# Cross-attention of two heads per core: job order of the first head, row-tiled folds, values first in the opening

## The chip, the cores and the metric

The kernel runs on the eight cores of one Trainium2 chip. Each core does two of the sixteen heads, for all 128 batches, and no core talks to another. The metric is the device time of one execution in microseconds, that is the time of the slowest core; three timed executions of the kernel before gave 212.98, 213.79 and 216.29 us.

## The reference

With 64 positions in x, 128 in h (64 of the context, then x), 16 heads of depth 64 and 128 model columns:

```
q = (x @ w_q).reshape(b, nh, seg_len, d)
k = (h @ w_k).reshape(b, nh, total, d)
v = (h @ w_v).reshape(b, nh, total, d)
r = (R[-total:] @ w_r).reshape(1, nh, total, d)
ac = jnp.einsum('bhid,bhjd->bhij', q + u1, k)
bd = jnp.einsum('bhid,bhjd->bhij', q + u2, r)     # then shifted by query position
s = jnp.where(causal, ac + bd, 0.0) / d ** 0.5    # zeros become -inf
att = (softmax(s) * att_mask @ v).reshape(b, seg_len, nh * d)
y = att @ mlp_w + x                               # then layer norm with gamma and beta
```

The reshape takes no transpose: a head is 4 rows of x (8 rows of h) times all 1024 weight columns, and these make its 64 queries (128 keys).

## The kernel before

Each core runs three blocks of 16 (the first: 11) numbered **slots**. `PROLOGUE` (block -1, slots 11 to 21) prepares head 0. `BODY` (block 0, slots 6 to 21) does head 0's attention and prepares head 1 beside it. `LAST` (block 1) does head 1's attention. Slots 16 to 21 of a block already start the next head's attention.

**Attention** works on 16 groups of 4 batch pairs. In slot i, TensorE makes the scores of group i (16 products of 64x64 tiles), then the value products of group i-4, then, after half of the slot's jobs, the transposes of group i-3. VectorE adds the position part to the scores (`prob<-psum,pos_in`), marks and reduces them. POOL makes the shift, ScalarE the exponentials (four a slot) and the copies of transposed probabilities and results (`probT`, `att`).

**Jobs** prepare the next head. A job makes its products in one of four PSUM banks, taken in turn, and one engine (two for tokens and folds) copies them out; TensorE may start a job only when the job four places before it is copied. The kinds:

- `tokens` (3): transposes of x and h, split by ScalarE into a high half and by VectorE into a low half;
- `fold` (4): the query weights times the position vectors, one full-height product per two weight blocks, also split in two;
- `pos` (16): the position scores from folds and x; VectorE copies them into one of four `pos_out` buffers, and SP stores 256 KB to `pos_dram`;
- `val` (16): values, copied by ScalarE (in the prologue every second by VectorE, `val_dve`) into one of eight `val_out` buffers and stored, 256 KB each;
- `key` (8 per half of the batches) and `query` (4 per half; two on VectorE, two, `query_act`, on ScalarE). After a half's last query both engines swap the halves of the queries (`swap_queries`, `qT<-qT`);
- `part` (two at slot 12, two at slot 20): output products of a half, 128 rows on 64x64 tiles.

Products of `pos`, `val`, `key` and `query` are of three rows (high by high, low by high, high by low), at lines 928 to 930. The operators of a value product are the token halves and the value weights' halves; the low halves of the three weights are made on POOL at setup, one after another.

The order of jobs is written out by lists of jobs that `spread` hands to ranges of slots; every engine then walks the same slots, and each waits for the others by counters. SP is one queue in program order: it issues loads and stores with waits in it. In each slot it issues the reload of the positions two groups ahead (`pos_in`, 256 KB), that of the values for two slots later (`val_in`, 256 KB), and the stores of the slot's jobs. At slot 14 (`LOAD_SLOT`) it first waits for all 16 position stores, at slot 18 for all 16 value stores, as the next head's reloads begin there. The residual rows of x (`y<-in_x`, four loads of 64 KB) are issued in slots 8 and 9, the next head's tokens at slot 14 of the prologue.

## Time and profile before

| | us |
|---|---|
| median of three timed executions | 213.79 (212.98 to 216.29) |
| the profiled execution | 214.91 |
| its span on the slowest core, 5 | 213.1 |
| spans of all cores | 200.9 to 213.1 |
| busy on core 5: TensorE, ScalarE, VectorE, POOL | 180.3, 138.5, 131.9, 57.3 |

Core 5 by slots, from the starts of its score products: the prologue's setup and jobs to 48.4 us (slot 16), slots 16 to 21 to 77.7, the first head's slots 6 and 7 to 86.7, slots 8 to 13 to 130.9, slots 14 and 15 to 137.4, slots 16 and 17 to 148.1, slots 18 to 21 to 169.4, then the second head's attention and the output. Start times in the rows are microseconds from the start of the span; PE is TensorE's products, PEld its weight loads, DVE VectorE, ACT ScalarE, SPq the queue of SyncE. Rows of a product overlap those that follow, so the distance between starts tells the pace. What stands in square brackets at a row's end is the idle time of its engine before it and who ended it.

### The profile page before, as it was taken

Reading aid. Unit: us, or ns where it says so; the run is one execution under the profiler, and the core shown is the slowest. Engines: PE = TensorE matmul, PEld = TensorE weight load, DVE = VectorE, ACT = ScalarE, POOL = GpSimd, SP = SyncE. Lnnn points to the kernel's source line nnn. Section 1 sums busy time; section 2 is a strip of 40 time slices with the busy share of each in tenths; the row PEclk is TensorE's granted clock in tenths of the full one; section 3 lists DMA queues with packets and bytes.
Section 4 is the critical chain, followed back from the end, with each engine's and each line's share of the span. In section 5 each row is a group of like instructions: output and inputs, shape, how many; then the busy total and the mean of one; then the engine's idle time right before and its main releaser. Section 6 shows DMA issues by size and latency. Waiting matters only on the chain.

```text
span 213.1 us, 6757 instructions; the slowest of 8 cores (200.9 to 213.1 us)
## 1 busy us (share of the span) xinstructions
PE 180.3 (85%) x2680; PEld 147.8 (69%) x2680; DVE 131.9 (62%) x263; ACT 138.5 (65%) x422; POOL 57.3 (27%) x114
## 2 busy tenths in 40 slices
PE   7939999979697699999499999969969959979870
PEld 6838888856485478888378987657859647767660
DVE  1107477763859858867266569534970679887474
ACT  2108821673369999977704299939983999979810
POOL 2004080000004522503201212522240245555611
PEclk9999999999699999999958999969999999999999
DMA  4999088769957982378986637689789366965210
GB/s 117 176 284 180 17 301 324 220 217 302 284 180 204 226 208 59 115 209 219 325 261 196 170 127 220 192 223 271 204 199 223 92 137 171 234 148 120 64 52 25
DMA packets 65435, 39.94 MB, mean 187 GB/s; under 512 B 35436, under 2 KB 56188, under 8 KB 65404
## 3 DMA queue, kind: packets, MB, share of 16 engines
q1 hardware_dynamic: 65404, 39.51, 68.6%
q8 instruction: 22, 0.36, 0.8%
q14 instruction: 9, 0.07, 0.3%
HBM read 22.19 MB, written 17.30 MB: 185 GB/s over the span
## 4 chain that ended last, share of the span: by engine, by line
PE 54%; ACT 16%; DMA 11%; issue 8%; DVE 4%; SPq 4%; POOL 1%; POOLq 0%; DVEq 0%; ACTq 0%
PE psum L928 10%; PE psum L929 8%; PE psum L930 8%; ACT prob L661 7%; PE psum L1069 6%; PE psum L1094 6%; DMA kT<-in_w_q 5%; PE psum L1082 4%; DMA pos_dram<-pos_out 4%; PE psum L952 3%; PE psum L1020 3%; ACT qT L634 3%; ACT qT L622 2%; DMA pos_in<-pos_dram 2%; ACT probT L642 2%
## 5 line engine op out<-in xcount | busy, mean ns | idle before, releaser
L661 ACT ACTIVATE prob<-prob,shift 128x128 f32<-128x128 f32 x128 | 49.7, 397 | 0.4 <-POOL shift L566 0.3
L857 DVE TENSOR_TENSOR prob<-psum,pos_in 128x512 f32<-128x512 f32 x32 | 22.1, 691 | 23.8 <-PE psum L1069 20.4
L559 POOL TENSOR_TENSOR prob<-prob,weight 128x512 f32<-128x512 f32 x32 | 33.3, 1040 | 2.5
L1094 PE MATMUL psum<-probT,val_in 128*64 128x64 f32 x512 | 23.0, 234 | 8.7 <-issue 5.2
L626 ACT ACTIVATE kT<-psum 128x512 f32<-128x512 f32 x32 | 18.6, 594 | 16.9 <-PE psum L930 16.3
L554 POOL TENSOR_TENSOR weight<-inverse,mask_i 128x4 f32<-128x4 f32 x32 | 6.4, 199 | 84.9 <-DVE inverse L874 84.9
L1094 PEld LDWEIGHTS psum<-probT,val_in 128*64 128x64 f32 x512 | 18.4, 142 | 12.5 <-issue 7.6
L777 DVE TENSOR_TENSOR pos_out<-psum,u2r 128x320 f32<-128x320 f32 (+3 forms) x32 | 18.4, 589 | 13.0 <-PE psum L930 6.8
L1069 PEld LDWEIGHTS psum<-kT,qT 64*64 64x64 f32 x1024 | 18.6, 139 | 10.1 <-issue 9.4
L661 ACT ACTIVATION_READ_ACCUMULATOR prob<-prob,shift 128x1 f32 x128 | 25.0, 195 | 0.0
L1082 PE MATMUL psum<-ident,prob 128*128 128x128 f32 x128 | 20.1, 281 | 4.8 <-ACT probT L642 4.8
L642 ACT ACTIVATE probT<-psum 128x512 f32<-128x512 f32 x32 | 19.0, 595 | 6.6 <-PE psum L1082 6.5
L1069 PE MATMUL psum<-kT,qT 64*64 64x64 f32 x1024 | 23.1, 230 | 0.0
L862 DVE SCALAR_TENSOR_TENSOR prob<-prob 128x512 f32<-128x512 f32 x32 | 22.1, 692 | 1.1
L868 DVE TENSOR_REDUCE least<-prob 128x4 f32<-128x512 f32 x32 | 21.9, 686 | 0.1
L1082 PEld LDWEIGHTS psum<-ident,prob 128*128 128x128 f32 x128 | 15.0, 143 | 8.1 <-issue 5.1
L615 ACT ACTIVATE val_out<-psum 128x512 f32<-128x512 f32 x24 | 14.3, 598 | 8.5 <-PE psum L930 8.0
L653 ACT ACTIVATE att<-psum 128x256 f32<-128x256 f32 x32 | 12.1, 378 | 11.5 <-PE psum L1094 11.4
L928 PE MATMUL psum<-hT_hi,wk_hi 128*128 128x512 f32 x32 | 14.8, 462 | 2.3 <-DVE val_out L789 2.2
L928 PE MATMUL psum<-wv_hi,hT_hi 128*128 128x512 f32 x32 | 15.1, 471 | 1.8 <-ACT val_out L615 1.4
L622 ACT ACTIVATE qT<-psum,u1s 64x512 f32<-64x512 f32 x16 | 11.1, 691 | 7.6 <-PE psum L930 7.2
L928 PE MATMUL psum<-fold_hi,xT_hi 128*128 128x320 f32 (+3 forms) x32 | 12.8, 400 | 3.1 <-DVE pos_out L777 3.1
(97 smaller groups left out, 347.2 us busy)
## 6 DMA issues: line engine op xcount, KB each, us to landing
pos_dram<-pos_out SPq DMA_DIRECT2D x32, 256.0 KB, 2.8
val_dram<-val_out SPq DMA_DIRECT2D x32, 256.0 KB, 4.7
pos_in<-pos_dram SPq DMA_DIRECT2D x32, 256.0 KB, 5.1
val_in<-val_dram SPq DMA_DIRECT2D x32, 256.0 KB, 5.2
h_tok<-in_h SPq DMA_DIRECT2D x2, 512.0 KB, 7.6
mlp<-in_mlp_w SPq DMA_DIRECT2D x2, 512.0 KB, 13.8
x_tok<-in_x SPq DMA_DIRECT2D x2, 256.0 KB, 3.6
att<-in_w_r SPq DMA_DIRECT2D x1, 512.0 KB, 5.2
```

The costliest lines, as they stand in the source:

```text
L559: nc.gpsimd.tensor_tensor(p, p, weight[:, g % 4, :].unsqueeze(2).to_broadcast([128, GP, TOT]), ALU.mult).then_inc(prob_done, 1)
L626: last = nc.scalar.activation(key_cols(g, c), ps.rearrange("k (t b) -> k b t", t=HR), ACT.Copy)
L642: nc.scalar.activation(probT[g % 2][:, :, :], transposed_bank(n, g).rearrange("j (p i) -> j p i", p=GP), ACT.Copy).then_inc(probT_done, 1)
L661: last_exp = nc.scalar.activation(e, e, ACT.Exp, bias=shift[:, g % 4, p:p + 1], scale=EXP_SCALE, accum_out=total[:, g % 4, p:p + 1])
L777: last = nc.vector.tensor_tensor(pos_out[k % 4][:, :].rearrange("b (a j) -> b a j", j=TOT)[:, :, 0:w], ps[:, 0:4 * w].rearrange("b (a j) - ...
L857: nc.vector.tensor_tensor(by_half(s), score_banks.rearrange("k e (r c) -> k e r c", c=NC), by_half(pos_in[g % 4][:, :]), ALU.add).then_inc ...
L862: nc.vector.scalar_tensor_tensor(out=s, in0=s, scalar=0.0, in1=s, op0=ALU.is_equal, op1=ALU.subtract).then_inc(scores_marked, 1)
L868: nc.vector.tensor_reduce(least[:, g % 4, :], s3, AX.X, ALU.min).then_inc(least_done, 1)
L928: nc.tensor.matmul(dst, lhs[0], rhs[0], start=True, stop=False)
L1069: last_mm = nc.tensor.matmul(score_cols(z, e, k), pair_queries(half, e, z, p), pair_keys(half, e, z, p), start=True, stop=True)
L1082: last_mm = nc.tensor.transpose(transposed_bank(n, g)[:, 128 * k:128 * (k + 1)], prob[g % 4][:, TOT * k:TOT * (k + 1)], ident[:, :])
L1094: last_mm = nc.tensor.matmul(values_bank(n, g)[HALF * z:HALF * (z + 1), SEG * k:SEG * (k + 1)], val_in[g % 4][:, 2 * k + z, :], probT[g % ...
```

## The change

- **Opening.** Four value jobs stand beside the folds in slot 12 where four key jobs stood. All eight key jobs stand between the position jobs of slot 13. In slot 14 two value jobs stand between the query jobs, and two more in slot 15; before, slot 14 had four queries and four values, slot 15 four values. To fit, w_v is loaded before w_k, VectorE makes the value weights' high half and ScalarE the key weights', and POOL's low halves come in the order values, keys, queries.
- **Folds.** A pair of fold jobs is made together, as eight products of half height (64 rows, 128 columns), each half in the bank of its own job, so that the even half of the columns is one job and the odd half the other. TensorE waits for both banks. The copies write the same places through a strided view.
- **First head.** Slots 6 and 7 take ten jobs (before eight), slots 8 to 13 take 28 (before 35), 14 and 15 eight (before four), 16 and 17 eight, of which three are queries and keys of the second half (before four values), 18 to 21 nine (before twelve); the output products are not counted here. The first value job stands right behind the first two token jobs.
- **Residual rows** are loaded in slots 6 and 7 instead of 8 and 9, in both heads.

The diff, cut to its core:

```diff
--- before.py
+++ after.py
@@ -58,4 +58,5 @@
     KEYS = [[job for c in range(NC) for job in ([(query_kind(c), (g, c))] if c < QUERIES else []) + [("key", (g, c))]] for g in range(2)]
-    LATE_VALUES = 8
-    EARLY_VALUES, MID_VALUES = 4, 8
+    START_VALUES, MID_VALUES_BODY, END_VALUES = 3, 5, 3
+    MID_KEYS, NEXT_KEYS = 7, 3
+    MID_VALUES = 8
@@ -78,10 +79,7 @@
         slots[SETUP] += TOKENS[2:]
-        slots[SETUP + 1] += TOKENS[:2] + FOLD[:2] + first[:1] + FOLD[2:3] + first[1:2] + FOLD[3:] + first[2:at_start]
-        rest = first[at_start:]
-        for k, job in enumerate(POS):
-            slots[SETUP + 2].append(job)
-            if k % 4 == 3 and rest:
-                slots[SETUP + 2].append(rest.pop(0))
-        slots[SETUP + 3] += rest + values[:EARLY_VALUES]
-        slots[SETUP + 4] += values[EARLY_VALUES:MID_VALUES]
+        slots[SETUP + 1] += TOKENS[:2] + FOLD[:2] + values[:1] + FOLD[2:] + values[1:at_start]
+        keys, queries, more = first[:NC], first[NC:], values[at_start:MID_VALUES]
+        slots[SETUP + 2] += mixed(POS, keys, 2)
+        slots[SETUP + 3] += queries[:1] + more[:1] + queries[1:2] + more[1:2] + queries[2:]
+        slots[SETUP + 4] += more[2:]
         spread(slots, values[MID_VALUES:], range(GROUPS, GROUPS + VALUE_LAG))
@@ -117,9 +115,14 @@
         if not last:
-            start = TOKENS + FOLD[:2] + VAL[:1] + FOLD[2:3] + VAL[1:2] + FOLD[3:] + VAL[2:5]
-            early = VAL[5:len(VAL) - LATE_VALUES]
-            others = sum(([a, b] for a, b in zip(KEYS[0], early)), []) + KEYS[0][len(early):]
-            spread(slots, start[:8], range(FIRST, FIRST + 2))
-            spread(slots, start[8:] + mixed(POS, others, 5), range(FIRST + 2, LOAD_SLOT))
-            spread(slots, VAL[len(VAL) - LATE_VALUES:], range(LOAD_SLOT, GROUPS + VALUE_LAG))
-            spread(slots, KEYS[1], range(GROUPS + VALUE_LAG, FIRST + GROUPS))
+            start = TOKENS[:2] + VAL[:1] + FOLD[:2] + VAL[1:2] + TOKENS[2:] + FOLD[2:] + VAL[2:3]
+            used = START_VALUES + MID_VALUES_BODY
+            values, keys = VAL[START_VALUES:used], KEYS[0][:MID_KEYS]
+            others = sum(([a, b] for a, b in zip(keys, values)), []) + keys[len(values):]
+            a, b, c, d, e = KEYS[0][MID_KEYS:]
+            f, g, h = VAL[used:used + END_VALUES]
+            last_values, next_keys = VAL[used + END_VALUES:], KEYS[1][:NEXT_KEYS]
+            spread(slots, start, range(FIRST, FIRST + 2))
+            spread(slots, mixed(POS, others, 4), range(FIRST + 2, LOAD_SLOT))
+            spread(slots, [a, b, f, c, d, g, e, h], range(LOAD_SLOT, GROUPS))
+            spread(slots, mixed(last_values, next_keys, 6), range(GROUPS, GROUPS + VALUE_LAG))
+            spread(slots, KEYS[1][NEXT_KEYS:], range(GROUPS + VALUE_LAG, FIRST + GROUPS))
             assert all(kind != "pos" for i in slots if i >= LOAD_SLOT for kind, _ in slots[i])
@@ -359,2 +362,7 @@
+        def fold_cols(tile, k):
+
+            view = tile[:, 0:NB * TOT].rearrange("m (c e t) -> m c e t", e=2, t=TOT)
+            return view[:, 4 * (k // 2):4 * (k // 2 + 1), k % 2, :]
+
         def key_order(tile):
@@ -431,4 +439,4 @@
             sp.dma_start(wq_raw, w_q).then_inc(wq_loaded, 16)
-            sp.dma_start(wk_raw, w_k).then_inc(wk_loaded, 16)
             sp.dma_start(wv_raw, w_v).then_inc(wv_loaded, 16)
+            sp.dma_start(wk_raw, w_k).then_inc(wk_loaded, 16)
             for z in range(2):
@@ -490,4 +498,4 @@
                         load_tokens(n + 2)
-                    if n >= 0 and i in (FIRST + 2, FIRST + 3):
-                        h = i - FIRST - 2
+                    if n >= 0 and i in (FIRST, FIRST + 1):
+                        h = i - FIRST
                         for z in range(2):
@@ -538,2 +546,4 @@
                                   mask_tok.rearrange("b (s c e) -> b s e c", s=XR, e=2)).then_inc(mask_ordered, 1)
+            pool.wait_ge(wv_high, 1)
+            nc.gpsimd.tensor_tensor(wv_lo[:, :], wv_raw, wv_hi[:, :].bitcast(F32), ALU.subtract).then_inc(wv_split, 1)
             pool.wait_ge(wk_high, 1)
@@ -543,4 +553,2 @@
             nc.gpsimd.tensor_tensor(wq_lo[:, :], wq_raw, wq_hi[:, :].bitcast(F32), ALU.subtract).then_inc(wq_split, 1)
-            pool.wait_ge(wv_high, 1)
-            nc.gpsimd.tensor_tensor(wv_lo[:, :], wv_raw, wv_hi[:, :].bitcast(F32), ALU.subtract).then_inc(wv_split, 1)
@@ -609,3 +617,4 @@
                     if kind == "fold":
-                        last = nc.scalar.activation(fold_hi[:, what * BANK:(what + 1) * BANK], ps, ACT.Copy, scale=SHRINK)
+                        last = nc.scalar.activation(fold_cols(fold_hi, what), ps.rearrange("m (c t) -> m c t", t=TOT), ACT.Copy,
+                                                    scale=SHRINK)
                     if kind == "val":
@@ -706,6 +715,5 @@
             block_program(-1, range(SETUP + 1, SETUP + 2))
+            act.wait_ge(wk_loaded, 16)
+            nc.scalar.activation(in_key_order(wk_hi[:, :]), key_order(wk_raw), ACT.Copy).then_inc(wk_high, 1)
             nc.scalar.activation(wq_hi[:, :], wq_raw, ACT.Copy).then_inc(wq_high, 1)
-
-            act.wait_ge(wv_loaded, 16)
-            nc.scalar.activation(wv_hi[:, :], wv_raw, ACT.Copy).then_inc(wv_high, 1)
             block_program(-1, range(SETUP + 2, FIRST + GROUPS))
@@ -763,5 +771,5 @@
                     if kind == "fold":
-                        part = slice(what * BANK, (what + 1) * BANK)
-                        last = nc.vector.scalar_tensor_tensor(out=fold_lo[:, part], in0=ps, scalar=SHRINK,
-                                                              in1=fold_hi[:, part].bitcast(F32), op0=ALU.mult, op1=ALU.subtract)
+                        last = nc.vector.scalar_tensor_tensor(out=fold_cols(fold_lo, what), in0=ps.rearrange("m (c t) -> m c t", t=TOT),
+                                                              scalar=SHRINK, in1=fold_cols(fold_hi, what).bitcast(F32),
+                                                              op0=ALU.mult, op1=ALU.subtract)
                     if kind == "pos":
@@ -908,4 +916,4 @@
-            dve.wait_ge(wk_loaded, 16)
-            nc.vector.tensor_copy(in_key_order(wk_hi[:, :]), key_order(wk_raw)).then_inc(wk_high, 1)
+            dve.wait_ge(wv_loaded, 16)
+            nc.vector.tensor_copy(wv_hi[:, :], wv_raw).then_inc(wv_high, 1)
             block_program(-1, range(SETUP + 1, SETUP + 2))
@@ -996,4 +1004,9 @@
                         continue
+                    if kind == "fold" and what % 2:
+                        continue
                     ps = job_bank[bank]
                     bank_free(n, slots, at)
+                    if kind == "fold":
+
+                        bank_free(n, slots, at + 1)
@@ -1018,5 +1031,10 @@
                         pe.wait_ge(wqT_copied, 2)
-                        for q in range(2):
-                            last = nc.tensor.matmul(ps[:, 256 * q:256 * (q + 1)], wqT[:, 2 * what + q, :], r_diag[n + 1][:, :],
-                                                    start=True, stop=True)
+                        for q in range(4):
+                            last = [nc.tensor.matmul(job_bank[bank_of(n, at + e)][:, TOT * q:TOT * (q + 1)],
+                                                     wqT[HALF * e:HALF * (e + 1), 2 * what + q, :],
+                                                     r_diag[n + 1][HALF * e:HALF * (e + 1), TOT * e:TOT * (e + 1)],
+                                                     start=True, stop=True) for e in range(2)]
+                        for last_mm in last:
+                            last_mm.then_inc(job_done, 1)
+                        continue
                     if kind == "pos":
```

What moves on the queues, at the three places that matter below.

SP's queue in slots 7 to 9 of the first head (y is the residual, pos_in and val_in the reloads, pos_out and val_out what jobs left). Before:

```order
L494 DMA y<-in_x 128x1x128 x2
L466 DMA pos_in<-pos_dram 128x4x128
L473 DMA val_in<-val_dram 128x8x64
L459 DMA val_dram<-val_out 128x512 x3
L448 DMA pos_dram<-pos_out 128x512
L494 DMA y<-in_x 128x1x128 x2
L466 DMA pos_in<-pos_dram 128x4x128
L473 DMA val_in<-val_dram 128x8x64
L448 DMA pos_dram<-pos_out 128x512
```

Now, from slot 6:

```order
L502 DMA y<-in_x 128x1x128 x2
L474 DMA pos_in<-pos_dram 128x4x128
L481 DMA val_in<-val_dram 128x8x64
L467 DMA val_dram<-val_out 128x512
L502 DMA y<-in_x 128x1x128 x2
L474 DMA pos_in<-pos_dram 128x4x128
L481 DMA val_in<-val_dram 128x8x64
L467 DMA val_dram<-val_out 128x512 x2
L474 DMA pos_in<-pos_dram 128x4x128
L481 DMA val_in<-val_dram 128x8x64
L456 DMA pos_dram<-pos_out 128x512 x2
```

The residual loads stand two slots earlier, the first value stores too, and the first position stores of slot 8 have only that slot's reloads ahead.

ScalarE in the prologue, from the folds on. Before:

```order
L610 ACTIVATE fold_hi<-psum 128x512 x2
L626 ACTIVATE kT<-psum 128x64x8
L610 ACTIVATE fold_hi<-psum 128x512
L626 ACTIVATE kT<-psum 128x64x8
L610 ACTIVATE fold_hi<-psum 128x512
L626 ACTIVATE kT<-psum 128x64x8 x2
L707 ACTIVATE wq_hi<-kT 128x1024
L710 ACTIVATE wv_hi<-att 128x1024
```

Now:

```order
L618 ACTIVATE fold_hi<-psum 128x4x128 x2
L624 ACTIVATE val_out<-psum 128x512
L618 ACTIVATE fold_hi<-psum 128x4x128 x2
L624 ACTIVATE val_out<-psum 128x512
L717 ACTIVATE wk_hi<-att 128x1024
L718 ACTIVATE wq_hi<-kT 128x1024
L635 ACTIVATE kT<-psum 128x64x8 x8
```

Values have taken the keys' place, and the high half of w_k stands behind them, directly ahead of the first key copy.

ScalarE from slot 19 of the first head on. Before (the second row of `qT` is the swap, in slot 20):

```order
L626 ACTIVATE kT<-psum 128x64x8
L661 ACTIVATE prob,total<-prob,shift 128x128 x4
L653 ACTIVATE att<-psum 128x16x16
L642 ACTIVATE probT<-psum 128x512
L622 ACTIVATE qT<-psum,u1s 64x256x2 x2
L634 ACTIVATE qT<-qT 64x256x8
L626 ACTIVATE kT<-psum 128x64x8 x2
```

Now (the swap is in slot 19):

```order
L662 ACTIVATE att<-psum 128x16x16
L631 ACTIVATE qT<-psum,u1s 64x256x2 x2
L651 ACTIVATE probT<-psum 128x512
L643 ACTIVATE qT<-qT 64x256x8
L635 ACTIVATE kT<-psum 128x64x8
L670 ACTIVATE prob,total<-prob,shift 128x128 x4
L662 ACTIVATE att<-psum 128x16x16
L651 ACTIVATE probT<-psum 128x512
L635 ACTIVATE kT<-psum 128x64x8 x2
```

The last query copy, the swap and one key copy stand one slot earlier, ahead of the output products' slot.

## Rows read from the trace of the kernel before

**Rows 1.** List of cores: us from first to last instruction, clock
```profile
core 5: 213.1 us, clock 0.966
core 6: 206.8 us, clock 0.950
```
**Rows 2.** Stages: length, busy (count) by engine, POOL last; PEclk, DMA share, GB/s
```profile
77.70:86.70 9.00, 9.00 (x137) 7.55 (x137) 7.29 (x13) 9.00 (x30) 2.65 (x6) 1.00 0.38 91
86.70:130.90 44.20, 41.10 (x563) 34.26 (x562) 28.55 (x57) 27.52 (x81) 9.23 (x20) 0.92 0.71 206
98.70:108.30 9.60, 6.50 (x77) 5.12 (x76) 3.13 (x7) 6.52 (x22) 1.40 (x3) 0.90 1.04 287
108.30:116.00 7.70, 7.70 (x74) 6.75 (x73) 5.93 (x11) 1.58 (x3) 1.39 (x3) 0.68 0.74 228
```
**Rows 3.** Timeline of TensorE: start, us, line, out<-in, count [idle before]
```profile
106.73 0.77 PE L928 MATMUL psum<-fold_hi,xT_hi 128*128 128x512 f32 x1 [3.10 <-DVE pos_out L777]
107.30 0.63 PE L929 MATMUL psum<-fold_lo,xT_hi 128*128 128x512 f32 x1
107.72 0.63 PE L930 MATMUL psum<-fold_hi,xT_lo 128*128 128x512 f32 x1
...
129.19 0.40 PE L928 MATMUL psum<-hT_hi,wk_hi 128*128 128x512 f32 x1
129.43 0.39 PE L929 MATMUL psum<-hT_lo,wk_hi 128*128 128x512 f32 x1
```
**Rows 4.** Timeline of VectorE, a position copy
```profile
106.03 0.56 DVE L777 TENSOR_TENSOR pos_out<-psum,u2r 128x384 f32<-128x384 f32 x1 [4.05 <-DMA pos_dram<-pos_out]
```
**Rows 5.** Timeline of SP's queue, slot 9
```profile
97.70 0.58 SPq L448 DMA_DIRECT2D pos_dram<-pos_out  x1
```
**Rows 6.** Chain that ended last: start, us, what; the late store
```profile
97.70 8.24 DMA pos_dram<-pos_out
```
**Rows 7.** Timeline of TensorE: two folds; output products of slot 12
```profile
17.85 1.89 PE L1020 MATMUL psum<-r_diag,wqT 128*128 128x256 f32 x8
...
117.28 3.72 PE L952 MATMUL psum<-mlp,att 64*64 64x128 f32 x128
```
**Rows 8.** Timeline of ScalarE in the prologue: weights' high half; query swap
```profile
25.13 1.05 ACT L707 ACTIVATE wq_hi<-kT 128x1024 fp32r<-128x1024 f32 x1
...
42.80 1.92 ACT L634 ACTIVATE qT<-qT 64x2048 f32<-64x2048 f32 x1
```
**Rows 9.** Timeline of POOL: the first weights' low half
```profile
17.32 2.37 POOL L540 TENSOR_TENSOR wk_lo<-att,wk_hi 128x1024 fp32r<-128x1024 f32 x1 [8.90 <-DVE wk_hi L910]
```
**Rows 10.** Timeline of SP's queue: first position reloads
```profile
47.32 1.27 SPq L466 DMA_DIRECT2D pos_in<-pos_dram  x2
```
**Rows 11.** Timeline of VectorE: the first score sum
```profile
52.15 0.69 DVE L857 TENSOR_TENSOR prob<-psum,pos_in 128x512 f32<-128x512 f32 x1 [2.96 <-DMA pos_in<-pos_dram]
```
**Rows 12.** Timeline of VectorE: low halves of two token jobs, slot 6
```profile
81.12 1.29 DVE L762 TENSOR_TENSOR hT_lo<-psum,hT_hi 128x512 fp32r<-128x512 f32 x2 [0.53 <-ACT hT_hi L608]
```
**Rows 13.** Timeline of TensorE: third token job, slot 6
```profile
80.30 0.60 PE L1013 MATMUL psum<-ident,x_tok 128*128 128x128 f32 x4
```
**Rows 14.** Timeline of TensorE: value products of slots 16 and 20
```profile
140.66 1.12 PE L1094 MATMUL psum<-probT,val_in 128*64 128x64 f32 x16 [2.54 <-issue]
...
158.44 0.69 PE L1094 MATMUL psum<-probT,val_in 128*64 128x64 f32 x16 [1.69 <-issue]
```
**Rows 15.** Timeline of ScalarE behind the output products of slot 20
```profile
163.40 0.60 ACT L642 ACTIVATE probT<-psum 128x512 f32<-128x512 f32 x1 [3.86 <-PE psum L1082]
164.12 1.40 ACT L622 ACTIVATE qT<-psum,u1s 64x512 f32<-64x512 f32 x2
165.61 1.92 ACT L634 ACTIVATE qT<-qT 64x2048 f32<-64x2048 f32 x1
```
**Rows 16.** DMA issues: out<-in, count, KB each, median us to landing
```profile
pos_dram<-pos_out SPq DMA_DIRECT2D x32, 256.0 KB, 2.8
```
**Rows 17.** The page: packets of the whole span
```profile
DMA packets 65435, 39.94 MB, mean 187 GB/s; under 512 B 35436, under 2 KB 56188, under 8 KB 65404
```

2 lines of the change are left out of this document (1 added, 1 removed).

## The prediction, as it was made before the result was known

> **What bounds the kernel now.** I read the list of cores first. Core 5 takes 213.1 us, core 6 206.8 [rows 1]; the profiled execution took 214.91 us, so 1.8 us lie around the span. That execution is 0.5% above the median of 213.79. So two things decide the time: what all cores share, and what core 5 alone suffers.
>
> Then the table by stage [rows 2]. From 86.7 to 130.9 us, where the second head's position products are made beside the first head's attention, TensorE is busy 41.10 of 44.20 us: this stage is bound by TensorE's queue, and moving its jobs about gains nothing by itself. Inside it lies the one large loss of core 5. TensorE stands 3.10 us before a position product at 106.73 us, and behind that gap its rows start 0.42 us apart where 0.24 us is normal [rows 3]: the granted clock fell from 2.4 to 1.2 GHz. The means 0.90 over 9.6 us and 0.68 over 7.7 us [rows 2] come to 6.8 us at the lower level, 3.4 us lost. Gap and clock cost 3.1 + 3.4 = 6.5 us, nearly the distance between core 5 and core 6.
>
> What ended the gap: VectorE waited 4.05 us before a position copy [rows 4] for the store that had last used its buffer. That store was issued at 97.70 us [rows 5], behind four residual loads and two reloads on SP's queue, and took 8.24 us [rows 6], while the transfers moved 287 GB/s at a share of 1.04 [rows 2]: the transfer engines were full.
>
> Two smaller gaps sit before value products, 2.54 us at 140.66 and 1.69 us at 158.44 [rows 14]: both wait for a reload that SP issues only after all stores of its kind have landed. From 163.40 us on ScalarE runs almost without pause, after having idled 3.86 us behind the output products [rows 15], and TensorE follows it.
>
> **Part by part.**
>
> *Opening, about -0.7 us.* The value products need the value weights' low half, which takes over POOL's first place (2.37 us, ending at 19.7 us [rows 9]); so the first value product starts where the first key product did. The key weights' high half is now ScalarE's, where the query weights' stood at 25.13 us [rows 8]; with two copies fewer ahead I put it at 23.5 to 24.5 us. POOL's 2.37 us follow, so the first key product is allowed at about 27.0 us, while TensorE reaches it at about 24.8, after one position product: a wait of 2.2 us. Among the 16 position products now stand 8 key products instead of 3, of 0.70 us each (three rows 0.235 us apart [rows 3]): 3.5 us. With the wait, and less about 1.1 us by which the first position product starts earlier, the last one ends 4.6 us later; the query swap, 1.92 us at 42.80 [rows 8], moves to about 47.8. Against that, SP issued the stores of four value jobs, two of them behind the swap, before the first position reload at 47.32 [rows 10]; now only two stand there, both of jobs ahead of the swap, so the reload goes out at about 46.5 us. The first score sum starts at 52.15 us, 2.96 us after its engine fell idle, on that reload [rows 11]; I expect 51.4. Ends: -1.5 (no key wait) and +4 (the wait also costs a stretch at 1.2 GHz, as the 2.54 us gap did).
>
> *Folds, 0 us.* The eight rows of two fold jobs, 256 columns each, take 1.89 us with their tail [rows 7], about 0.215 us a row and 0.86 us a job. The change has 16 rows of 128 columns for two jobs. No row shows two half-height tiles of this width. The nearest are the output products, 128 rows of 128 columns on 64x64 tiles in 3.72 us [rows 7]: 0.029 us a row, a quarter of the 0.107 that half a fold row takes, so four tiles run beside each other. Two folds then cost 0.86 us (two tiles side by side) or 1.72 us (one after another, as before); I take the first, so 1.7 us of TensorE are saved per head. Nothing of it reaches the end: the waits of the next point and, in the opening, of the value weights cover it. If the cover went, it would be -1.7 us.
>
> *Start of the first head, +0.9 us.* The first value product now stands directly behind the second token job, and waits until VectorE has split both token halves, 81.12 + 1.29 = 82.4 us [rows 12]. TensorE is there at 80.3, where the next token job stood before [rows 13]: a wait of 2.1 us. The first position product waits about 0.5 us for the last fold's low half. Together 2.6 against 1.7 saved. Ends: -1 and +2.6 (nothing saved).
>
> *Residual loads, -6.5 us on core 5.* Moved to slots 6 and 7, they fall where the share is 0.38 [rows 2], and their 0.26 MB leave the place ahead of the late store. On SP they stand ahead of those slots' reloads by about 2 us; these are wanted two slots later. With the earlier start of the values, three value stores no longer share slot 8 with the first position stores. I take the gap as gone; ends: 0 and -6.5.
>
> *Slots 8 to 13, 0 us.* 35 jobs become 28. Without the gap the stage took 44.2 - 6.5 = 37.7 us; seven jobs of 0.70 us fewer give 32.8. The jobs are done elsewhere on the same engine.
>
> *Slots 14 to 17, +0.5 us.* The last position product now stands last in slot 13, behind VectorE's query swap, so its store leaves about 0.4 us later relative to TensorE; slots 14 and 15 have four jobs instead of two but nothing else in front of slot 16's values. The 2.54 us become about 3.0. Ends: -1.5 (four-job slots give the reloads more time) and +2 (a longer stretch at the lower clock).
>
> *Slots 18 to 21 and on, -1.8 us.* ScalarE's query copy (1.40 us), swap (1.92 us) [rows 15] and one key copy (0.5 us) move from behind the output products of slot 20 to slot 19, where ScalarE can do them during the 3.86 us it idled: -3.9 us. The products of these two jobs, 1.4 us, go ahead of the output products: +1.4. Between the last value product and slot 20's values there are five jobs instead of six, so that wait grows by 0.7. Ends: -3.5 and +0.5.
>
> Sum for core 5: 214.9 - 0.7 + 0.9 - 6.5 + 0.5 - 1.8 = 207.3 us. For core 6, without the 6.5: 206.8 + 1.8 - 1.1 = 207.5 us. Two cores being this near each other, I forecast **207.4 us**.
>
> **The rivals.**
>
> *The gap stays or moves.* The two reloads just ahead of the late store were 0.52 MB, twice the residual loads, and they stay. Then the time is 214.9 - 1.1 = 213.8 us. For it: the share of 1.04; position stores come closer together. Against it: only one core shows the gap.
>
> *The transfers become the bound: slower.* Slots 8 to 13 issue 16 position stores, 5 value stores and 12 reloads of 0.262 MB: 8.65 MB, before in 44.2 us (206 GB/s with one value store more [rows 2]), now in 32.8: 264 GB/s, against 287 where the engines were full [rows 2]. If a position store regularly lands later than the distance to the fourth position product after it (7 jobs and one slot's attention, about 6.4 us), TensorE stops there, as in the gap, in two places instead of one: 213.8 + 6.5 = 220.3 us. For it: a store took 8.24 us [rows 6]; against it: the median of these stores is 2.8 us [rows 16].
>
> The Trainium skill ("DMA: Bandwidth & Descriptors", Specifications) gives about 358 GB/s of HBM per core, with 512 B as the least piece for full rate. By that figure 8.65 MB would take an estimated 24 us and this rival would have no chance; the trace's 287 GB/s decides, since 35436 of the 65435 packets are under 512 B [rows 17].
>
> *The opening loses.* The key wait of 2.2 us with a stretch at 1.2 GHz behind it makes the opening +4 instead of -0.7: 207.4 + 4.7 = 212.1 us. For it: after 2.54 us of idling the value product took 1.12 us, at the lower clock; against it: after 1.69 us it took 0.69 [rows 14], and this wait lies between.
>
> **Numbers.** The forecast has 0.55, with a range of its own from 203.5 to 209.5 us; the gap that stays 0.25; the opening 0.11; the transfers 0.09. The range 203 to 213.5 us takes in the forecast, the opening and most of the gap's case. Two per cent, about what a measurement of this kernel tells from no change, are 209.5 and 218.1 us. Faster: 0.53 of the forecast's 0.55 and 0.05 of a gap that shrinks, 0.58. Slower: 0.09 and a little for two losses at once, 0.10. The rest, 0.32, is within.
>
> **What would show it.** In the new trace: no TensorE idle over 1 us in slots 8 to 13 on any core, and no position store above 6 us there; one wait of about 2 us before the first key product near 25 us; the first score sum at 51 to 52 us; a wait of about 2 us before the first value product of the first head; a wait of 2 to 3 us at slot 16's values; ScalarE without its long idle before the last head. The prediction is wrong if position copies still wait for stores on the slowest core, if the first score sum comes after 54 us, or if ScalarE idles over 3 us behind slot 20's output products.

## The result, and the profile after

The changed kernel takes 214.31 us (median of 20 executions) against 213.33 us (20 executions) of the kernel before on the same chip: a ratio of 1.0074, with a 95% interval of 1.0040 to 1.0108. So it is 0.7% slower, where 207.4 us were forecast, with a range that ended at 213.5. In comparisons, executions in which a whole die was disturbed are left out.

Three rows of the list of cores, columns as in [rows 1]:

```profile
core: us from the first to the last instruction, mean granted TensorE clock
core 0: 213.6 us, clock 0.931
...
core 2: 206.5 us, clock 0.955
...
core 5: 209.4 us, clock 0.965
```

Core 5 lost its gap and 3.7 us of [rows 1]; the slowest is now core 0, at about the span that core 5 had. The typical core got worse: the median span of the eight is 205.6 us before and 210.1 us now. One execution each overstates this; over the executions compared below the median core goes from 207.0 to 209.2 us.

**The opening.** TensorE on core 0 at the first key product (start, duration, line, operands; idle time before it in brackets), then the clock of that stretch and of the next (the number before the last two is the granted clock):

```profile
26.87 0.63 PE L936 MATMUL psum<-hT_hi,wk_hi 128*128 128x512 f32 x1 [1.99 <-POOL wk_lo L550]
27.30 0.63 PE L937 MATMUL psum<-hT_lo,wk_hi 128*128 128x512 f32 x1
27.72 0.63 PE L938 MATMUL psum<-hT_hi,wk_lo 128*128 128x512 f32 x1
...
30.56 0.39 PE L937 MATMUL psum<-hT_lo,wk_hi 128*128 128x512 f32 x1
30.79 0.39 PE L938 MATMUL psum<-hT_hi,wk_lo 128*128 128x512 f32 x1
```

```profile
26.80:30.20 3.40, 3.33 (x9) 2.97 (x10) 0.56 (x1) 0.60 (x1) 2.25 (x1) 0.53 0.16 60
30.20:33.60 3.40, 3.40 (x17) 2.96 (x16) 1.71 (x3) 1.11 (x2) 0.00 (x0) 0.97 0.45 167
```

The wait of 2.0 us is the forecast one, and it stands on all eight cores (1.98 to 2.01 us). Behind it, on seven of them, the rows are 0.43 us apart instead of 0.23: the clock is at its lower level, 1.2 GHz, for 3.4 us, and in that time 9 products are done where the next stretch does 17. Core 4 is the eighth: it waited as long and kept its clock. Its first key product and its first scores:

```profile
27.89 0.47 PE L936 MATMUL psum<-hT_hi,wk_hi 128*128 128x512 f32 x1 [1.99 <-POOL wk_lo L550]
28.20 0.39 PE L937 MATMUL psum<-hT_lo,wk_hi 128*128 128x512 f32 x1
...
50.96 1.13 PE L1087 MATMUL psum<-kT,qT 64*64 64x64 f32 x32 [2.79 <-ACT qT L643]
```

From the first key product to the first scores this core takes 23.1 us, the seven others 24.6 each. So the fall of the clock alone costs 1.5 us here.

The consequences run on. Core 0's VectorE, ScalarE's swap, SP's queue, TensorE at the first scores, and two pieces of the chain of waits (start, length, what):

```profile
43.07 0.69 DVE L785 TENSOR_TENSOR pos_out<-psum,u2r 128x512 f32<-128x512 f32 x1 [0.79 <-PE psum L938]
...
56.87 0.69 DVE L865 TENSOR_TENSOR prob<-psum,pos_in 128x512 f32<-128x512 f32 x1 [5.36 <-DMA pos_in<-pos_dram]
```

```profile
49.55 1.91 ACT L643 ACTIVATE qT<-qT 64x2048 f32<-64x2048 f32 x1
```

```profile
44.17 0.43 SPq L429 DMA_DIRECT2D x_tok<-in_x  x1
44.64 0.46 SPq L430 DMA_DIRECT2D h_tok<-in_h  x1
45.14 2.77 SPq L467 DMA_DIRECT2D val_dram<-val_out  x2
48.09 1.19 SPq L474 DMA_DIRECT2D pos_in<-pos_dram  x2
```

```profile
51.51 1.14 PE L1087 MATMUL psum<-kT,qT 64*64 64x64 f32 x32 [2.82 <-ACT qT L643]
52.58 0.79 PE L936 MATMUL psum<-wv_hi,hT_hi 128*128 128x512 f32 x1
53.17 0.63 PE L937 MATMUL psum<-wv_lo,hT_hi 128*128 128x512 f32 x1
```

```profile
43.79 4.21 DMA pos_dram<-pos_out
48.09 8.68 DMA pos_in<-pos_dram
```

The last position copy starts at 43.07 us (forecast 42.3, that is 4.6 us after the 37.7 of core 5 before), the swap at 49.55 (forecast 47.8; before 42.80 [rows 8]), the reload leaves at 48.09 (46.5; before 47.32 [rows 10]), right behind the landing of the last position store. The first score sum starts at 56.87 us, not at 51.4 (52.15 in [rows 11]): the forecast's own limit was 54. Two losses here were in no term. TensorE waits 2.82 us for the swap, because only two value jobs stand behind the last query where eight stood, and its rows are again 0.43 us apart, on all eight cores. And the reload lands 8.68 us after its issue (7.7 as the median of the cores), where [rows 10, 11] give 4.8 to the score sum: the tokens of the next head, 768 KB, now leave 3.5 us ahead of it, and before 8.2 us (medians of the cores, from the second token load).

**The first head.** Slots 8 to 13 on core 0 (columns as in [rows 2]), and the start of the head on TensorE:

```profile
96.10:128.90 32.80, 32.64 (x541) 27.97 (x540) 25.98 (x52) 22.07 (x73) 9.14 (x20) 1.00 0.84 250
```

```profile
86.62 0.60 PE L1100 MATMUL psum<-ident,prob 128*128 128x128 f32 x4
89.10 0.47 PE L936 MATMUL psum<-wv_hi,hT_hi 128*128 128x512 f32 x1 [1.88 <-DVE hT_lo L770]
```

Slots 8 to 13 take 32.8 us, exactly as worked out, at full clock and 250 GB/s; no core has a TensorE gap over 0.7 us in them, so the gap of [rows 3] is gone. The first value product waits 1.88 us (forecast 2.1).

**The last slots.** The wait at slot 16's values, forecast at 3.0 us, is gone on every core; in its place stand 1.05 us before slot 15's value product and 0.8 us before slot 16's scores. ScalarE's idle time behind slot 20's output products, 3.86 us in [rows 15], is 0.8 to 1.7 us on six cores. On the other two, cores 0 and 4, it is 4.1 and 4.0 us, over the limit of 3 us that the prediction set as a sign of being wrong, and core 0 is the slowest of all. TensorE, then ScalarE, on core 0, and the clock of that stretch:

```profile
159.68 0.78 PE L1112 MATMUL psum<-probT,val_in 128*64 128x64 f32 x16 [2.17 <-issue]
160.38 5.24 PE L960 MATMUL psum<-mlp,att 64*64 64x128 f32 x128
```

```profile
166.25 0.60 ACT L651 ACTIVATE probT<-psum 128x512 f32<-128x512 f32 x1 [4.07 <-PE psum L1100]
```

```profile
160.30:163.70 3.40, 3.40 (x67) 3.32 (x68) 0.54 (x1) 1.89 (x9) 1.39 (x3) 0.52 0.98 222
```

These two cores waited over 2 us before slot 20's value product (the trace names no releaser), and the output products behind took 5.24 and 4.64 us at the lower clock; [rows 7] have 3.72. Slots 16 to 21 take 30.7 and 30.9 us on them, 28.0 to 29.6 on the others.

### The profile page after: what moved, and what is told of

Same layout as the page of the kernel before. It is cut to its first block, busy times and chain, and to the rows that moved or that the text cites. A ratio compares the mean times of both kernels' runs of the same rounds, so it can differ in the third digit from the quotient of the medians.

```text
span 213.6 us, 6818 instructions; the slowest of 8 cores (206.5 to 213.6 us)
## 1 busy us (share of the span) xinstructions
PE 178.8 (84%) x2712; PEld 146.9 (69%) x2712; DVE 130.9 (61%) x263; ACT 139.2 (65%) x422; POOL 58.7 (27%) x114
## 4 chain that ended last, share of the span: by engine, by line
PE 44%; ACT 18%; DMA 15%; DVE 9%; issue 7%; POOL 4%; SPq 2%; POOLq 0%; DVEq 0%; ACTq 0%
PE psum L936 9%; ACT prob L670 8%; PE psum L938 8%; PE psum L937 8%; DMA kT<-in_w_q 4%; PE psum L960 4%; PE psum L1112 4%; DMA pos_in<-pos_dram 4%; PE psum L1087 4%; PE psum L1100 4%; DMA val_in<-val_dram 3%; DMA val_dram<-val_out 2%; DMA pos_dram<-pos_out 2%; ACT probT L651 2%; DVE prob L865 2%
## 5 line engine op out<-in xcount | busy, mean ns | idle before, releaser
L1112 PE MATMUL psum<-probT,val_in 128*64 128x64 f32 x512 | 22.5, 231 | 7.9 <-DMA val_in<-val_dram 4.7
L574 POOL TENSOR_TENSOR shift<-least,minus_scale 128x4 f32<-128x4 f32 x32 | 8.8, 274 | 34.6 <-DVE least L876 34.6
L937 PE MATMUL psum<-wv_lo,hT_hi 128*128 128x512 f32 x32 | 13.6, 424 | 0.0
```

Source lines behind the costliest of these rows:

```text
L937: nc.tensor.matmul(dst, lhs[0], rhs[1], start=False, stop=False)
L1112: last_mm = nc.tensor.matmul(values_bank(n, g)[HALF * z:HALF * (z + 1), SEG * k:SEG * (k + 1)], val_in[g % 4][:, 2 * k + z, :], probT[g % ...
```

## The experiments

Each timed kernel also lists the span of every core. From these spans two numbers are worked out below: the mean, over executions, of the median core, and of the slowest. Twenty executions of the kernel before, timed beside the first four experiments, give 207.0 and 210.4 us, eighteen of the changed one 209.2 and 212.5: the slowest core is 3.3 us above the median one in both. Before, each core is the slowest one to three times; in the changed kernel core 0 is in seven of eighteen. The experiments ran in four sets, on three chips, each with the kernel before beside it, so ratios of different sets are compared with care: the median core of the kernel before lies between 207.0 and 208.4 us in these sets.

### Token loads later, keys later, both, and the opening of before

Theory A put the loss in the opening, half of it on the token loads and half on the key wait; theory B put it in the first head.

```diff
-    TOKEN_SLOT = SETUP + 3
+    TOKEN_SLOT = SETUP + 5
```

> The change, with the second head's token loads (x and h, 0.75 MB) issued in slot 16 of the prologue instead of slot 14, that is behind the first two position reloads. Theory A (the change loses its time in the opening, half of it because the first position reload now queues right behind these loads: 8.7 us from issue to the first score sum against 4.7 before): the first score sum comes at about 53 us instead of 56.9, limited then by the query swap, and the time falls by 3 to 4 us to about 211 us, ratio 0.985 to 0.99 to the kernel before. Theory B (the opening's delay is taken up by the idle time of slots 16 to 21, and the loss is in the first head): first score sum the same 53 us, time within 1 us of the change, ratio 1.003 to 1.008.

Measured: 1.0054 (1.0013 to 1.0095). The reload now lands after 3.6 us instead of 7.7 (medians), and the first score sum comes 3.4 us earlier, but the time hardly moves: in the profiles 1.3 us are left at slot 6 and nothing at the last head. TensorE had felt little of the late sum: in the changed kernel it waits before the key product of slot 16 on five cores, 0.8 to 2.7 us, a mean of 1.1 over all eight, and these waits are what went. The token half of theory A falls.

```diff
-        slots[SETUP + 2] += mixed(POS, keys, 2)
+        slots[SETUP + 2] += POS[:4] + mixed(POS[4:], keys, 3)
```

> The change, with the first four position jobs of the prologue put ahead of the first key job, so that the key weights' low half is ready when TensorE comes to it. Theory A: the 2.0 us wait at 25 us and the stretch at 1.2 GHz behind it go, the last position copy comes 3 to 3.7 us earlier (39.5 instead of 43.1 us), the token loads and the first reload with it; first score sum about 53 us, time about 211 us, ratio 0.985 to 0.99. Theory B: time within 1 us of the change, ratio 1.003 to 1.008.

Measured: 0.9902 (0.9867 to 0.9937), 1.7% under the changed kernel. No key product waits any more, and on no core does the clock fall behind the first one. Everything else of the new opening is still there, the 2.8 us wait for the swap too, on all cores with the lower clock behind it, and a reload that lands after 7.1 us.

> The change with both edits: token loads in slot 16, four position jobs ahead of the first key job. Theory A: first score sum at 49 to 50 us, bounded by the query swap and the reload's own 4.7 us; time 208 to 210 us, ratio 0.975 to 0.985. If the two edits remove the same delay twice, no lower than the better of the two alone. Theory B: ratio 1.003 to 1.008.

Measured: 0.9893 (0.9854 to 0.9932), the same as with the keys alone.

```diff
-        slots[SETUP + 1] += TOKENS[:2] + FOLD[:2] + values[:1] + FOLD[2:] + values[1:at_start]
+        slots[SETUP + 1] += TOKENS[:2] + FOLD[:2] + first[:1] + FOLD[2:] + first[1:at_start]
...
```

> The change with the opening of the kernel before: loads, halves of the weights and job order of the prologue as they were, the folds still in row-tiled pairs. What is left of the change is the first head's order, the residual loads and the folds. Theory A: first score sum at 51 to 52.5 us as before, time 209 to 210 us, ratio 0.98 to 0.985: these parts gain, and the opening hid it. Theory B: ratio 1.00 to 1.008, with the loss in slots 6 to 8 and 14 to 21.

(The rest of the edit puts back the prologue lists, the two weight loads and who makes which half.) Measured: 0.9917 (0.9883 to 0.9951). Theory B falls, and so does the idea that the rest of the change gives the forecast gain: without the new opening it is worth 0.8%. With the keys later the new opening does as well (0.9902) as the old one does: the key wait, with the clock behind it, is within the noise the whole of the opening's loss, and the swap wait and the late reload do not show in the time.

The time from the first fold to the first scores, as the median of the cores in each profile, shows the step most cleanly: 30.8 us before, 34.6 changed, 34.8 with the tokens later, 31.4 with the keys later, 30.8 with the old opening.

### The residual loads alone, the opening alone, the old lists, the queries first

```diff
-                    if n >= 0 and i in (FIRST + 2, FIRST + 3):
-                        h = i - FIRST - 2
+                    if n >= 0 and i in (FIRST, FIRST + 1):
+                        h = i - FIRST
```

> The kernel before with the residual rows of x loaded in slots 6 and 7 instead of 8 and 9, and nothing else. Theory P, the prediction's own: the gap in slots 8 to 13 is a regular cost of the slowest core and these loads make it; the time falls by 4 to 6.5 us, a ratio of 0.97 to 0.98. Theory C: core 5 of the one profiled execution was an outlier. In the executions timed so far the slowest core of the kernel before is 3.3 us above the median core on average and is a different one each time, so that at most a part of those 3.3 us can be had: a ratio of 0.993 to 1.002.

Measured, in the kernel before: 0.9890 (0.9849 to 0.9932), a gain of 2.4 us, between the two theories' numbers. The rows of the two profiles say why. Position copies that wait for a store in the first head: 19 rows on all eight cores before, 6 rows on four cores now (7 on three with the old opening and the old lists, the experiment after next). So the cost was regular, not core 5's alone (theory C is wrong in that), but on the other cores the waits were 0.2 to 2.2 us and TensorE, with four banks ahead, mostly did not feel them (one other gap over 0.7 us before a position product, 1.24 us on core 3); core 5's 4.05 us [rows 4] were the largest of 19.

The new opening alone, put into the kernel before (the reverse of the fourth edit above, with folds as before):

> The kernel before with the new opening alone (value jobs beside the folds, keys between positions, values between queries, weights loaded and split in the new order); folds at full height, lists of the first head and residual loads as before. Theory A: the opening is the loss. First scores of the median core at 51 to 52 us instead of 47.9, a ratio of 1.012 to 1.022. Theory B: the opening loses only together with the row-tiled folds or the new lists: 0.998 to 1.005.

Measured: 1.0101 (1.0032 to 1.0170). From the first fold to the first scores it takes 34.8 us, as in the changed kernel. The opening loses by itself, by a little less than theory A's 1.012 to 1.022.

```diff
-            start = TOKENS[:2] + VAL[:1] + FOLD[:2] + VAL[1:2] + TOKENS[2:] + FOLD[2:] + VAL[2:3]
...
+            start = TOKENS + FOLD[:2] + VAL[:2] + FOLD[2:] + VAL[2:5]
...
```

> The changed kernel with the opening of before and the first head's lists of before (a pair of folds kept together), so that of the change only the row-tiled folds and the earlier residual loads are left. The same with the new lists gave 0.9917. By the prediction's terms the lists are worth +0.9, +0.5 and -1.8 us, so this would be 0.2 per cent slower than that, 0.993 to 0.995. Rival D: all of the gain is the lists', and this gives 0.998 to 1.002. Rival E: the lists cost, the folds gain 1.7 us on the path: 0.984 to 0.990.

Measured: 0.9908 (0.9866 to 0.9950), the same as with the new lists (0.9917). Nearly all of that gain is the residual loads' (0.9890).

```diff
-        slots[SETUP + 3] += queries[:1] + more[:1] + queries[1:2] + more[1:2] + queries[2:]
+        slots[SETUP + 3] += queries + more[:2]
...
```

> The changed kernel with the keys behind the fourth position product (alone 0.9902) and the four queries in a row at the start of slot 14, with the four value jobs behind them. Theory A: the second loss of the opening is that only two value jobs stand between the last query and the first scores, so TensorE waits 2.8 us for ScalarE's swap and falls to the lower clock behind it; now the wait shrinks to under 1.5 us, first scores come 1 to 2 us earlier than with the keys alone (47.6 to 49.8 us there), and the ratio is 0.980 to 0.986. Rival F: the first score sum waits for the position reload anyway, and the time stays at 0.988 to 0.992.

Six executions gave a median of 214.71 us; no ratio is on record, and what follows is read from the profile alone. SP's queue on core 0:

```profile
43.48 0.44 SPq L430 DMA_DIRECT2D h_tok<-in_h  x1
49.56 1.62 SPq L467 DMA_DIRECT2D val_dram<-val_out  x2
51.36 0.98 SPq L474 DMA_DIRECT2D pos_in<-pos_dram  x2
```

```profile
54.68 0.69 DVE L865 TENSOR_TENSOR prob<-psum,pos_in 128x512 f32<-128x512 f32 x1 [5.14 <-DMA pos_in<-pos_dram]
```

The swap wait went from 2.8 to 0.8 us as theory A said, but SP stood 5.6 us at the stores of values that are now copied after the swap, with the position reload behind them. TensorE's gaps over 0.7 us between the first scores and slot 6 grew from a mean of 4.3 us a core, with the keys later alone, to 7.9. Rival F's mechanism is the one seen: the score sum waits for the reload. Its number was not measured.

### Residual loads late again, tokens first, reload first

The reverse of the residual edit, in the changed kernel:

> The changed kernel with the residual rows loaded in slots 8 and 9 again, as before; all else as changed. Alone in the kernel before, the earlier loads gave 0.989. Theory R: they are the one part that gains, because in slots 8 and 9 they stand ahead of position stores that TensorE waits for; then this is 0.8 to 1.5 per cent slower than the changed kernel, a ratio of 1.015 to 1.022, and gaps of 2 to 4 us before position products in slots 8 to 13 come back on one or two cores. Rival L: the new lists take the gap away as well (fewer jobs, the values started earlier), so the loads no longer matter: 1.004 to 1.010.

Measured: 1.0148 (1.0070 to 1.0225); 21 position copies on all eight cores wait for stores, up to 3.67 us, against 7 rows on four cores in the changed kernel. The ratio is theory R's rather than rival L's, but its interval reaches into L's 1.004 to 1.010 and overlaps that of the changed kernel (1.0040 to 1.0108), so a loss is likely here and not shown. Theory R's TensorE gaps of 2 to 4 us did not come back (0.9 us at most before a position product). Nor is the count of rows a price: the next version has 13 on six cores.

```diff
-            start = TOKENS[:2] + VAL[:1] + FOLD[:2] + VAL[1:2] + TOKENS[2:] + FOLD[2:] + VAL[2:3]
+            start = TOKENS + FOLD[:2] + VAL[:2] + FOLD[2:] + VAL[2:3]
...
```

> The changed kernel with the opening of before (alone 0.9917) and, at the start of the first head, all three token jobs and two folds ahead of the first value product. Theory S: the wait of 1.9 to 2.1 us before the first value product lies on the path of every core and goes: slot 8 of the first head comes 1.0 to 2.0 us earlier than the 90.4 us of the median core there, and the ratio is 0.982 to 0.988. Rival: the pair of folds waits for its two banks instead, as with the old lists (1.3 and 1.1 us), and nothing is gained: 0.990 to 0.993.

Measured: 0.9778 (0.9718 to 0.9839). Beside the old opening alone, which ran on another chip, the median core's span falls from 205.4 to 203.6 us, and in the profiles slot 8 comes 1.8 us earlier (88.6 instead of 90.4, median), as theory S said. The ratios differ by more, 1.4%. TensorE's gaps over 0.7 us in slots 6 and 7 shrink from a mean of 2.0 to 0.9 us a core (the rival's bank wait is part of what is left), and its time at the lower clock in slots 6 to 13 from 1.9 to 0.3 us.

```diff
-                    if slots is PROLOGUE and i == LOAD_SLOT:
-                        store_jobs(n, slots, jobs)
...
-                    if slots is not PROLOGUE or i != LOAD_SLOT:
-                        store_jobs(n, slots, jobs)
+                    store_jobs(n, slots, jobs)
...
```

> The changed kernel with the opening of before, and in slot 14 of the prologue SP issues the first two position reloads ahead of the stores of the slot's values, where it now waits for the value copies behind the query swap. Theory Q: the first score sum waits for that reload in every version (52 to 57 us, while the scores are done at 48 to 52), so the reload leaves 4 to 6 us earlier, slot 17 of the prologue starts 2 to 4 us before the 55.5 us of the median core, and the ratio is 0.975 to 0.986. Rival V: the value stores and the token loads are then late instead, the value reloads of slots 20 and 21 set the start of the first head, and slot 6 stays at 77 us: 0.990 to 0.996.

Measured: 0.9771 (0.9720 to 0.9822). SP and the first score sum on core 0:

```profile
37.73 1.29 SPq L433 DMA_DIRECT2D h_tok<-in_h  x1
40.90 0.38 SPq L477 DMA_DIRECT2D pos_in<-pos_dram  x1
44.46 2.91 SPq L470 DMA_DIRECT2D val_dram<-val_out  x4
```

```profile
48.26 0.69 DVE L866 TENSOR_TENSOR prob<-psum,pos_in 128x512 f32<-128x512 f32 x1
```

The sum no longer waits for a reload, and slot 17 of the median core starts at 53.4 us instead of 55.5. It is theory Q's mechanism, and rival V's fear did not come: slot 6 is 1.7 us earlier as well. Against the old opening alone (on another chip) the median time falls from 210.4 to 208.8 us, 0.8%; by the ratios it would be 1.5%.

> The changed kernel with the keys behind the fourth position product, the four queries in a row, and the two reloads ahead of the value stores. With the first two alone the swap wait went (2.8 to 0.8 us), but the reload left at 49.75 us instead of 48.1, the gap before slot 17's key product grew from 2.8 to 4 to 6 us, and the time was not better than before. Theory Q: that lost time is the reload's place behind the value stores; with it moved, the gap falls under 1.5 us and the ratio is 0.975 to 0.986, 4 us or more under the run without it. Rival V, as in the run beside it: slot 6 stays at 78 to 80 us and the ratio at 0.990 to 1.000.

Measured: 0.9839 (0.9779 to 0.9899). With the key wait, the swap wait and the late reload out of it, the new opening is no better than the old one with the same repair.

### Both gains together, keys one later, folds at full height

> The changed kernel with the opening of before, all three token jobs and two folds ahead of the first value product (with the old opening 0.9778), and the two position reloads ahead of the value stores in slot 14 of the prologue (with the old opening 0.9771). Theory G: the two lie at different places of one path, the start of the first head and its slots 16 and 17 in the prologue, so they add: 2.5 to 3 us under either, a ratio of 0.963 to 0.970. Rival H: an earlier start makes the value reloads late, and the second gain goes into that wait: 0.972 to 0.978.

Measured: 0.9565 (0.9504 to 0.9626), 206.10 us against 215.51 of the kernel before on that chip, whose executions spread widely there. By spans the median core falls to 201.1 us, 3.5 under the reload alone and 2.5 under the start alone, both measured on another chip. This version beats both kernels. Theory G holds, and by spans its size too; the ratio lies lower than its 0.963 to 0.970, for which the spread of the kernel before may be the reason.

```diff
-        slots[SETUP + 2] += mixed(POS, keys, 2)
+        slots[SETUP + 2] += POS[:1] + mixed(POS[1:], keys, 2)
```

> The changed kernel with the first key product behind two position products instead of one, and all other keys one place later; nothing else. The wait should shrink from 2.0 to about 1.3 us. Theory K: the loss is mostly the stretch at 1.2 GHz that follows a wait this long; behind 1.3 us it does not come, as it does not behind the 1.4 us wait before a value product with the old opening, so the first scores of the median core come at 49 to 50 us instead of 51.8 and the ratio is 0.992 to 0.998. Theory W: the wait alone counts, so only 0.7 us are won: 51 us, 1.002 to 1.006.

Measured: 0.9886 (0.9825 to 0.9947). The wait shrank from 2.0 to 1.5 us, and the clock fell behind it on one core of eight instead of seven. Core 0, its first key products and the clock of the stretch around them, then core 1:

```profile
27.27 0.55 PE L936 MATMUL psum<-hT_hi,wk_hi 128*128 128x512 f32 x1 [1.49 <-POOL wk_lo L550]
27.62 0.63 PE L937 MATMUL psum<-hT_lo,wk_hi 128*128 128x512 f32 x1
```

```profile
27.20:30.90 3.70, 3.63 (x10) 3.00 (x11) 0.62 (x1) 0.60 (x1) 2.27 (x1) 0.54 0.54 202
```

```profile
28.35 0.47 PE L936 MATMUL psum<-hT_hi,wk_hi 128*128 128x512 f32 x1 [1.47 <-POOL wk_lo L550]
28.66 0.40 PE L937 MATMUL psum<-hT_lo,wk_hi 128*128 128x512 f32 x1
```

```profile
28.30:31.70 3.40, 3.35 (x16) 2.90 (x17) 1.32 (x2) 0.94 (x2) 2.26 (x1) 1.00 0.44 166
```

From the first key product to the first scores core 0 takes 24.1 us and each of the others 22.6: the clock's part is 1.5 us again, as between core 4 and the rest of the changed kernel. From the first fold to the first scores the median core takes 33.1 us, the changed kernel 34.6, and no wait at all 31.4. So of the 3.2 us between the last two, the clock is 1.5 and the wait about 1.7. Theory K named the mechanism and sized the clock rightly. Its first scores at 49 to 50 us came at 50.6 because the wait shrank by 0.5 us instead of 0.7 and the folds began later in this profile. Behind the swap's 2.8 us, too, the clock fell on three cores here, where it fell on eight. By spans the median core falls from 209.2 to 207.5 us, which fits these parts; the ratio says more, again beside a kernel before whose executions spread widely.

> The first kernel of this call with the folds at full height again, one after another, each waiting for its own bank alone. The prediction priced the row tiling at nothing on the path, since the waits behind it take the 1.7 us: then this is the same within 0.3 per cent. Rival M: with the token jobs ahead there is no wait behind the folds any more, and the full 1.7 us come on top in the first head: 0.8 per cent slower. Rival N: a pair waits for two banks, and the single folds are faster by up to 0.5 per cent.

Measured: 0.9587 (0.9523 to 0.9650), 205.99 us: the same. A pair of folds on TensorE beside two full-height ones (core 1 of the version with both gains, core 0 of this one):

```profile
82.03 1.16 PE L1034 MATMUL psum<-r_diag,wqT 64*128 64x128 f32 x16 [0.94 <-DVE hT_lo L771]
```

```profile
80.47 1.94 PE L1028 MATMUL psum<-r_diag,wqT 128*128 128x256 f32 x8
```

Side by side two folds take 1.16 us with their tail instead of 1.94, which is 1.6 us for the two pairs of a head (forecast 1.7). But the first pair waits 0.9 to 1.3 us on every core, because a pair needs two free banks and the second is that of a token job just made; the single folds do not wait. What is left, 0.3 to 0.6 us, is less than this comparison can tell. The zero is measured in this version, with the token jobs ahead; in the changed kernel, where the prediction had the waits cover the gain, it was not measured.

## Why the prediction was wrong

| step | forecast, us | measured |
|---|---|---|
| opening | -0.7 | +2.2 (alone in the kernel before, 1.0101), +3.4 (taken out of the changed one, 1.0074 to 0.9917, two sets) |
| folds | 0 | 0 (206.10 against 205.99 us, with the token jobs ahead) |
| start of the first head | +0.9 | about +1.8 (span of the median core, with the value wait and without it, old opening) |
| residual loads | -6.5 on core 5 | -2.4 (alone, 0.9890), -1.6 (1.0148 to 1.0074, intervals overlap) |
| slots 8 to 13 | 32.8 us long | 32.8 |
| slots 8 to 21, the lists | -1.3 | about -1.8 (span of the median core, old lists to new, with the start repaired) |

With the start and the lists set against each other, the measured parts sum to between -0.2 (2.2 - 2.4) and +1.8 us (3.4 - 1.6); 0.7% of 213.33 is +1.6. From the forecast, 207.4, to the result, 214.31, it is 6.9 us. By the table the opening was off by 2.9 to 4.1 us and the residual loads by 4.1 to 4.9. Either miss alone would have left the time near 212 us or below, inside the range; it took both.

- **The first step that failed is the opening.** Its events were foreseen: the wait (2.2 forecast, 2.0 found) and its place. Its price was not. The sum took -0.7: TensorE keeps its clock, and the reload, leaving at 46.5 us, covers the wait. The clock fell on seven cores of eight, which costs 1.5 us, and the reload left at 48.1. The step's upper end, +4, is what came: 3.9 us at the first scores and 4.9 at the first score sum, both from the first fold and as medians. The prediction put this into a rival with a chance of 0.11, since one wait of 1.69 us had kept the clock while one of 2.54 us had not [rows 14]. The trace of the kernel before held a nearer case: on core 5 TensorE waited 2.24 us before a key product of slot 16. Its rows, and the clock of the stretch:

```profile
55.03 0.60 PE L928 MATMUL psum<-hT_hi,wk_hi 128*128 128x512 f32 x1 [2.24 <-DVE val_out L789]
55.44 0.63 PE L929 MATMUL psum<-hT_lo,wk_hi 128*128 128x512 f32 x1
```

```profile
54.90:58.30 3.40, 3.27 (x37) 2.32 (x38) 2.67 (x4) 1.75 (x7) 0.00 (x0) 0.55 1.09 323
```

Waits of 2.2 to 2.8 us stand there on five cores of that trace, and the lower clock followed on all five, as it did on a sixth after 1.5 us. That rival, at 212.1 us, is what happened, with the residual loads missed as well; the gap that stays, whose 213.8 us lies nearer to the result, is not.
- **Two consequences were left out of the sum.** The jobs that covered ScalarE's swap were moved away from behind it (eight values to two), which makes a second wait of 2.8 us with the lower clock behind it. And the token loads came near the reload, which took 4 us longer to land for it. Both turned out to be covered: with the keys later both are still there and the time is that of the old opening, and moving the tokens gave nothing.
- **The residual loads' step had the right mechanism and the wrong size:** -2.4 us where -6.5 was forecast, the largest miss in the sum. The 6.5 us were one core's in one execution. What such a core loses can only be won down to the next slowest core, and over twenty executions the slowest is 3.3 us above the median, whichever it is. The forecast for core 6, 207.5 us, did not repair this: both numbers lean on one execution, in which the other cores lay lower than they do on average.
- **The start of the head** was priced by its waits alone. Measured, the wait came with the lower clock on some cores (1.9 us of it a core with the old opening, 0.3 without the wait).
- **The last slots** came near their sum by other events. The wait at slot 16's values did not grow to 3.0 us but went, and two waits of 1.8 us together came on every core. The long idle of ScalarE went on six cores and stayed on two, the slowest among them, where a wait of over 2 us brought the lower clock once more.
- **The folds' zero** has another reason in the version where it was measured, the wait for the second bank. **The length of slots 8 to 13 and the key wait's length** came as worked out. The transfers did not become the bound: 250 GB/s at a share of 0.84 on core 0, 7 position copies late on four cores, none of them core 0.

What stays open: why TensorE waits 1.7 to 6 us before the value products of slot 20 of the prologue on every core of every version (the releaser is the value reload on some cores, the copy of the probabilities on others), and where the 1.3 us that moving the token loads leaves at slot 6 are lost again.

## What to carry to other kernels

Price a new TensorE wait as the wait plus the rows behind it at the lower clock, whenever a wait of its size has once been followed by it; then ask what stood behind the waiting instruction as cover and is no longer there. Look for such a wait on all cores and in the whole trace, not only at the two rows that come to hand. A gap on the slowest core of one profile is worth at most the distance to the other cores over many executions. On a single in-order queue, a load that somebody waits for belongs ahead of stores that themselves still wait: that exchange alone took 1.7 us at slot 6 here, and 0.8 to 1.5% of the time.

## What the runs showed of the hardware

- Waits of 2.0 us before the first key product were followed by 3.4 us at 1.2 GHz on seven of eight cores, and on seven of eight again in each of the two other versions with that wait (tokens later, residual loads late). Waits of 2.2 us at this place (the new opening alone) were followed by the lower clock on all eight, waits of 1.5 us on one of eight, and a wait of 1.4 us before a value product with the old opening on none.
- The same wait with the fall and without it: 24.6 against 23.1 us from the first key product to the first scores in the changed kernel, 24.1 against 22.6 with the keys one later. So 3.4 us at the lower level cost 1.5 us there.
- A 256 KB reload landed after 7.7 us (median) with 768 KB of token loads issued 3.5 us ahead of it on the same queue and two value stores of 256 KB between, after 3.6 us with the tokens behind it and the two stores still ahead, and after 4.8 us with the tokens 3.1 us ahead and no store between (the reload ahead of the stores). The Trainium skill ("DMA: Bandwidth & Descriptors", Queues, rings and completion order) says that what one engine issues goes to one ring on each transfer engine, and that a ring's descriptors are consumed in order; these numbers agree with it.
- The slowest of the eight cores is 3.3 us above the median one in the executions compared, for either kernel. Before, no core is the slowest more than three times in twenty; in the changed kernel core 0 is in seven of eighteen.
